# Value weighting in 64x32 TensorE tiles, and the second layer's transposed input made on VectorE

## The diff under test

The value weighting takes one matmul per head and graph: weights of 64 rows by 32 columns, 64 moving columns, and the two graphs write two different PSUM banks. `p_t` has no zero blocks any more and is made by one transpose of 128 partitions, where there were two of 64. The reads of `ps_y` by ScalarE and VectorE follow the new layout. The bank that held TensorE's transposes serves as the second bank of `ps_y`.

TensorE's transposes of layer 1's input are gone. In layer 0, VectorE transposes each finished output in blocks of 32x32 into `z_t`, and the sync engine stores it with four more DMAs into `hidden_t`, in a layout in which the four blocks of rows lie side by side; layer 1 loads from there. `x_t` of layer 0 is given in the same layout, and the copies `keep_xh` and `keep_xl` put it in order.

```diff
@@ sync engine
+            def store_zt(row):
+                for qd in range(QUADS):
+                    src = z_t[Q * qd:Q * qd + Q, :].rearrange("p (r k) -> p r k", r=HG)
+                    dst = hidden_t[bass.ds(row, P), qd * P:(qd + 1) * P].rearrange("(r p) k -> p r k", r=HG)
+                    sp.dma_start(dst, src).then_inc(zt_stored, LOADED)
...
+                if s.layer == 0:
+                    sp.wait_ge(zt_ready, s.count(1) + ZT_CREDIT)
+                    sp.sem_inc(passed, 1)
+                    store_zt(s.pair(0)[1])
@@ TensorE
-            def transpose_x(b):
-                for t in range(KT):
-                    last = nc.tensor.transpose(ps_t[:, t * P:(t + 1) * P], x_in[b][:, t * P:(t + 1) * P], idn[:])
-                last.then_inc(t_done, 1)
...
-                if s.has(AHEAD) and s.pair(AHEAD)[0] > 0:
-                    pe.wait_ge(ident_in, LOADED)
-                    pe.wait_ge(x_loaded[s.k % 4], s.ring(AHEAD, 4))
-                    pe.wait_ge(xt_kept, s.count(AHEAD))
-                    transpose_x(s.k % 4)
...
-                        last = nc.tensor.matmul(ps_y[DH * hh:DH * hh + DH, g * P:(g + 1) * P],
-                                                v_s[s.k % 2][:, DH * h:DH * h + DH],
-                                                p_t[:, c, :, :].rearrange("p b n -> p (b n)"),
-                                                start=True, stop=True)
+                        for b in range(2):
+                            rows = slice(b * NODES, (b + 1) * NODES)
+                            last = nc.tensor.matmul(ps_y[DH * hh:DH * hh + DH, b, g * NODES:(g + 1) * NODES],
+                                                    v_s[s.k % 2][rows, DH * h:DH * h + DH],
+                                                    p_t[rows, c, :], start=True, stop=True)
@@ ScalarE
             def keep_xh(par, p, src):
-                nc.scalar.copy(xt_h[par][:, :, p * P:(p + 1) * P],
-                               src[:].rearrange("p (t c) -> p t c", t=KT)).then_inc(xh_kept, 1)
+                nc.scalar.copy(xt_h[par][:, :, p * P:(p + 1) * P].rearrange("p t (q c) -> p t q c", q=QUADS),
+                               src[:].rearrange("p (q t c) -> p t q c", q=QUADS, t=KT)).then_inc(xh_kept, 1)
@@ VectorE
             def transpose_p(b):
-                for g in range(2):
-                    rows = slice(NODES * g, NODES * g + NODES)
-                    last = nc.vector.transpose(p_t[rows, :, g, :],
-                                               e_s[b][rows, :].rearrange("p (h c) -> p h c", h=H))
-                last.then_inc(pt_ready, 1)
+                nc.vector.transpose(p_t[:], e_s[b][:].rearrange("p (h c) -> p h c", h=H)).then_inc(pt_ready, 1)
...
+            def transpose_z(b):
+                nc.vector.transpose(z_t[:].rearrange("p (r t c) -> p t r c", r=HG, t=KT),
+                                    z_out[b][:].rearrange("p (t r c) -> p t r c", r=HG, t=KT)).then_inc(zt_ready, 1)
...
+                if s.layer == 0:
+                    dve.wait_ge(out_ready, s.count(0) + Z_CREDIT)
+                    dve.wait_ge(zt_stored, s.count(1, ZT_LOADED))
+                    transpose_z(1 - b)
```

More of the change, by code:

```diff
@@ L31 @@
 UNROLL = 2 * GROUP
+QUADS = P // Q
 LOOPS = PAIRS // UNROLL - 1
@@ L42, with gnn_kernel @@
 LOADED = 16
-def gnn_kernel(nc, x, x_t, adj, ident, eye, weights, out):
+def gnn_kernel(nc, x, x_t, adj, eye, weights, out):
     ctx = ExitStack()
@@ L58, in gnn_kernel @@
         hidden = nc.dram_tensor("hidden", [PAIRS * P, E], FP32, kind="Internal").ap()
+        hidden_t = nc.dram_tensor("hidden_t", [(PAIRS + 1) * P, E], FP32, kind="Internal").ap()
         sources = [x, hidden]
-        t_sources = [x_t, hidden]
         targets = [hidden, out]
@@ L73, in gnn_kernel @@
         b_p = sb("b_p", [P, LAYERS, E])
-        idn = sb("idn", [P, P])
         adj_i = sb("adj_i", [P, NODES], INT32)
@@ L89, in gnn_kernel @@
         e_s = [sb(f"e_s{b}", [P, H * NODES]) for b in range(2)]
-        p_t = sb("p_t", [P, H, 2, NODES])
+        p_t = sb("p_t", [P, H, NODES])
         y_h = sb("y_h", [P, E], FP32R)
@@ L94, in gnn_kernel @@
         z_out = [sb(f"z_out{b}", [P, E]) for b in range(2)]
+        z_t = sb("z_t", [P, E])
         red = sb("red", [P, H * HALVES])
@@ L108, in gnn_kernel @@
         ps_v = pb("ps_v", [P, E])
-        ps_t = pb("ps_t", [P, KT * P])
-        ps_y = pb("ps_y", [P, E])
+        ps_y = pb("ps_y", [P, 2, E])
         ps_z = pb("ps_z", [P, E])
-        ident_in = sem("ident_in")
         const_in = sem("const_in")
@@ L131, in gnn_kernel @@
         v_done = sem("v_done")
-        t_done = sem("t_done")
+        zt_blank = sem("zt_blank")
+        zt_ready = sem("zt_ready")
+        zt_stored = sem("zt_stored")
         s_done = sem("s_done")
@@ L154, in gnn_kernel @@
         out_ready = sem("out_ready")
-        V_CREDIT = YL_CREDIT = Z_CREDIT = 1
+        V_CREDIT = YL_CREDIT = Z_CREDIT = ZT_CREDIT = 1
+        ZT_LOADED = QUADS * LOADED
         SOFTMAX_STEPS = 4
@@ L226, in wait_qk_split, with y_of, rows_of @@
             eng.wait_ge(wq_low, layer + 1)
+        def y_of(ps):
+            return ps[:, :, 0:KT * NODES].rearrange("p b (g n) -> p g b n", g=KT)
+        def rows_of(y):
+            return y[:].rearrange("p (g b n) -> p g b n", g=KT, b=2)
         block = ctx.enter_context(nc.Block())
@@ L237, in load_x @@
             def load_x(layer, row, b):
-                sp.dma_start(x_in[b][:], t_sources[layer][bass.ds(row, P), :]).then_inc(x_loaded[b], LOADED)
+                if layer > 0:
+                    src = hidden_t[bass.ds(row + P, P), :]
+                else:
+                    src = x_t[bass.ds(row, P), :]
+                sp.dma_start(x_in[b][:], src).then_inc(x_loaded[b], LOADED)
+            def store_zt(row):
[3 more added lines that the diff above has]
+                    sp.dma_start(dst, src).then_inc(zt_stored, LOADED)
             def load_w_k(layer, half):
@@ L276, in _ @@
             sp.dma_start(x_res[0][:], sources[0][0:P, :]).then_inc(res_loaded[0], LOADED)
-            sp.dma_start(idn[:], ident).then_inc(ident_in, LOADED)
             wait_qk_split(sp, 0)
@@ L295, in slot @@
                     if layer > 0:
-                        sp.wait_ge(stored[s.k % 2], s.ring(LOAD - PAIRS, 2, 1))
+                        sp.wait_ge(zt_stored, s.count(LOAD - PAIRS + 3, ZT_LOADED))
                         sp.sem_inc(passed, 1)
@@ L316, in slot, with last_zt @@
                     load_w_rest(s.layer + 1)
-            run_slots(sp, slot, loops=LOOPS - 1)
+            def last_zt(layer):
+                sp.wait_ge(zt_ready, PAIRS + 1 + ZT_CREDIT)
+                store_zt(PAIRS * P)
+            run_slots(sp, slot, between=last_zt, loops=LOOPS - 1)
             for b in range(2):
@@ L432, in slot @@
                 pe.wait_ge(yl_kept, s.count(0) + YL_CREDIT)
+                pe.sem_inc(passed, 1)
                 for g in range(KT):
@@ L543, in keep_next_xh @@
                 k = s.k + plus
[L544 to L550, removed]
+                act.wait_ge(v_done, s.count(plus + 1))
+                act.wait_ge(x_loaded[k % 4], s.ring(AHEAD + plus, 4))
+                keep_xh((k // GROUP) % 2, k % GROUP, x_in[k % 4])
             def keep_tiles(s, tiles):
@@ L571, in slot @@
                 act.wait_ge(pv_done, s.count(1))
-                nc.scalar.copy(y_h[:], ps_y[:]).then_inc(yh_kept, 1)
+                nc.scalar.copy(rows_of(y_h), y_of(ps_y)).then_inc(yh_kept, 1)
                 if s.has(3):
@@ L626, in transpose_p @@
             def transpose_p(b):
-                for g in range(2):
-                    rows = slice(NODES * g, NODES * g + NODES)
-                    last = nc.vector.transpose(p_t[rows, :, g, :],
-                                               e_s[b][rows, :].rearrange("p (h c) -> p h c", h=H))
-                last.then_inc(pt_ready, 1)
+                nc.vector.transpose(p_t[:], e_s[b][:].rearrange("p (h c) -> p h c", h=H)).then_inc(pt_ready, 1)
             def keep_xl(par, p, src):
                 cols = slice(p * P, (p + 1) * P)
-                nc.vector.tensor_tensor(xt_l[par][:, :, cols], src[:].rearrange("p (t c) -> p t c", t=KT),
-                                        xt_h[par][:, :, cols].bitcast(FP32), ALU.subtract).then_inc(xt_kept, 1)
+                nc.vector.tensor_tensor(xt_l[par][:, :, cols].rearrange("p t (q c) -> p t q c", q=QUADS),
+                                        src[:].rearrange("p (q t c) -> p t q c", q=QUADS, t=KT),
+                                        xt_h[par][:, :, cols].bitcast(FP32).rearrange("p t (q c) -> p t q c", q=QUADS),
+                                        ALU.subtract).then_inc(xt_kept, 1)
+            def transpose_z(b):
+                nc.vector.transpose(z_t[:].rearrange("p (r t c) -> p t r c", r=HG, t=KT),
+                                    z_out[b][:].rearrange("p (t r c) -> p t r c", r=HG, t=KT)).then_inc(zt_ready, 1)
```

(29 more changed lines are left out.)

## What the kernel has to compute

```python
qkv = (x @ Wqkv + bqkv).reshape(b, n, 3, h, dh)      # b=128 graphs, n=64, h=16, dh=32
q, k, v = ...                                        # (b, h, n, dh)
mask = adj + eye(n) > 0
scores = where(mask, einsum('bhnd,bhmd->bhnm', q, k) / sqrt(dh), min)
y = einsum('bhnm,bhmd->bhnd', softmax(scores), v).reshape(b, n, e)
out = y @ Wproj + bproj
x = layernorm(x + out)                               # once per layer, two layers
```

## The kernel as it stood

| what | value |
|---|---|
| time, median of 3 (lowest, highest) | 1882.13 us (1878.47, 1887.28) |
| the profiled execution, its span | 1878.23 us, 1876.5 us |
| granted TensorE clock, mean | 0.992 |
| PE busy | 1782.4 us (95%), 14592 matmuls |
| DVE busy | 1615.1 us (86%) |
| ACT busy | 1140.5 us (61%) |
| POOL (GpSimd) busy | 679.6 us (36%) |
| chain of waits that ended last | PE 54%, DVE 22%, ACT 15%, issue 7% |

### Its profile

One profiled execution on the slowest core, in us unless ns is written; L12 is line 12 of the kernel. 1 busy time (PEld: TensorE's weight loads), 2 busy tenths in 40 slices (PEclk: granted clock), 3 DMA queues, 4 the chain that ended last, 5 costly groups with the idle time before them and its releaser, 6 DMA issues.

```text
span 1876.5 us, 39239 instructions
## 1 busy us (share of the span) xinstructions
PE 1782.4 (95%) x14592; PEld 1394.0 (74%) x14592; DVE 1615.1 (86%) x2318; ACT 1140.5 (61%) x1803; POOL 679.6 (36%) x779
## 2 busy tenths in 40 slices
PE   7899999999999999999989999999999999999985
PEld 5677777777777777777767777777777777777764
DVE  4888998888898888898888888888888888888987
ACT  5566666656656666665656656665666666566562
POOL 1333433433333333344453333333333333333333
PEclk9999999999999999999999999999999999999998
DMA  6111211111111111122211121111111112112111
GB/s 188 35 52 52 68 52 52 67 53 51 64 57 51 58 62 52 51 68 96 96 52 52 52 69 51 52 65 55 52 62 58 51 52 64 56 52 68 35 35 46
DMA packets 63834, 112.65 MB, mean 60 GB/s; under 512 B 8768, under 2 KB 10944, under 8 KB 63680
## 3 DMA queue, kind: packets, MB, share of 16 engines
q1 hardware_dynamic: 63680, 110.27, 17.8%
HBM read 76.69 MB, written 33.55 MB: 59 GB/s over the span
## 4 chain that ended last, share of the span: by engine, by line
PE 54%; DVE 22%; ACT 15%; issue 7%; DMA 0%; POOL 0%; SPq 0%; ACTq 0%; POOLq 0%; DVEq 0%
ACT e_s L488 11%; PE ps_qk L327 7%; PE ps_qk L329 7%; PE ps_qk L328 7%; PE ps_z L327 5%; DVE red_x L599 5%; PE ps_z L329 4%; PE ps_z L328 4%; PE ps_v L329 4%; PE ps_v L327 4%; PE ps_v L328 4%; DVE red L622 4%; DVE y_l L711 3%; PE ps_y L437 3%; DVE t_s L617 3%
## 5 line engine op out<-in xcount | busy, mean ns | idle before, releaser
L488 ACT ACTIVATE e_s<-t_s 32x512 f32<-32x512 f32 x1024 | 644.4, 629 | 392.5 <-DVE t_s L617 381.6
L327 PE MATMUL ps_qk<-xt_h,wqk_l 128*128 128x512 f32 x1024 | 417.2, 407 | 24.1 <-issue 13.2
L329 PE MATMUL ps_qk<-xt_h,wqk_h 128*128 128x512 f32 x1024 | 406.9, 397 | 0.0
L328 PE MATMUL ps_qk<-xt_l,wqk_h 128*128 128x512 f32 x1024 | 405.8, 396 | 0.0
L785 POOL TENSOR_SCALAR var_eps<-mean_var 128x1 f32<-128x1 f32 x128 | 29.7, 232 | 911.1 <-DVE mean_var L734 911.1
L742 POOL TENSOR_TENSOR e_s<-e_s,row_inv 128x1024 f32<-128x1024 f32 x128 | 253.0, 1976 | 199.2 <-DVE row_inv L624 199.2
L629 DVE STREAM_TRANSPOSE p_t<-e_s 64x1024 f32<-64x1024 f32 x256 | 316.4, 1236 | 4.2 <-POOL e_s L742 2.5
L327 PEld LDWEIGHTS ps_qk<-xt_h,wqk_l 128*128 128x128 f32 x1024 | 193.3, 189 | 90.2 <-issue 38.4
L327 PE MATMUL ps_z<-wp_h,y_l 128*128 128x512 f32 x512 | 213.3, 417 | 45.5 <-DVE y_l L711 40.8
L329 PEld LDWEIGHTS ps_qk<-xt_h,wqk_h 128*128 128x128 f32 x1024 | 193.5, 189 | 46.6
L328 PEld LDWEIGHTS ps_qk<-xt_l,wqk_h 128*128 128x128 f32 x1024 | 193.5, 189 | 42.9
(11 more groups left out here) (51 smaller groups left out, 2559.0 us busy)
## 6 DMA issues: line engine op xcount, KB each, us to landing
x_in<-x_t SPq DMA_DIRECT2D x64, 256.0 KB, 2.8
x_res<-x SPq DMA_DIRECT2D x64, 256.0 KB, 2.8
hidden<-z_out SPq DMA_DIRECT2D x64, 256.0 KB, 2.0
x_in<-hidden SPq DMA_DIRECT2D x64, 256.0 KB, 2.8
x_res<-hidden SPq DMA_DIRECT2D x64, 256.0 KB, 2.7
out<-z_out SPq DMA_DIRECT2D x64, 256.0 KB, 2.0
w_stage<-wqkv SPq DMA_DIRECT2D x4, 1024.0 KB, 7.4
w_stage<-wqkv SPq DMA_DIRECT2D x4, 512.0 KB, 4.4
```

The lines of the kernel that those rows point to most:

```text
L327: nc.tensor.matmul(ps, lhs_l(t), rhs_h(t), start=(t == 0), stop=False)
L328: nc.tensor.matmul(ps, lhs_h(t), rhs_l(t), start=False, stop=False)
L329: last = nc.tensor.matmul(ps, lhs_h(t), rhs_h(t), start=False, stop=(t == KT - 1))
L488: last = nc.scalar.activation(e[r_m:r_m + Q, :, nh, :], t[r_n:r_n + Q, :, mh, :], ACT.Exp, scale=SCALE)
```

## Measured

Run time went up by 1.3%.

The changed kernel takes 1908.64 us (median of 4 runs, 1907.15 to 1909.89), the kernel before 1883.93 us in the same comparison: a ratio of 1.0134, 95% interval 1.0106 to 1.0161. It is slower by 1.3%, about 25 us.

A forecast was written before the change was run, and what follows sets the result against it. The prediction took TensorE to bound the kernel where the change acts. From 1882 us, +100 (value weighting) - 34 (removed transposes) - 20 (VectorE's relief) = +46 us gave about 1928 us, range 1830 to 1957.

The forecast's parts named there:

- its own sum: Whole kernel: +100 for the value weighting, -34 for removed TensorE transposes, -20 for VectorE's relief, +46 us in all.
- Each weight load and matmul costs 22 to 27 ns, so 32 more cost about 100 us: Value weighting on TensorE: 32 more matmuls a slot cost 0.70 to 0.86 us, 90 to 110 us over 128 slots.
- The rival of the prediction: Value weighting: eight free tiles halve the spacing to about 13 ns, keeping 1.01 us; 1828 us; faster by over 0.5%: 0.28.
- The removed TensorE transposes give back 34 us: Layer 1's input transposes on TensorE: 0.53 us from start to next work, in 64 slots, 34 us saved.
- TensorE bounds the kernel: Stretch of layer 0: TensorE busy 193.75 of 200 us, VectorE 175.88, so TensorE's time for a slot counts.
- VectorE's relief gives back some 20 us: Projection's wait for y_l, 41 us: VectorE loses 158 us of softmax transposes, gains about 40; some 20 us may return.
- The further stores and longer patterns should stay off the path: Four further stores and longer copy patterns: claimed to stay off the path, with no cost in the sum.

## Afterwards

### Why the prediction was right in its direction and wrong in its reason

The prediction was 1928 us with a range of 1830 to 1957 us, slower as the likeliest. The kernel measured 1908.64 us against 1883.93 us, slower by 1.34% (1.06% to 1.61%). Time and sign were covered, but by luck: the cost that made the forecast slower does not exist, and the cost that made the kernel slower was not in the sum. With the tiles at the 19 us less that they measured, its own sum gives 1882 - 19 - 34 - 20 = 1809 us, which lies outside its range.

**The main cause of the outcome.** In the third slot of each group of four pairs, VectorE makes xt_l, the low part of the transposed input (a subtraction with both inputs in SBUF). It comes to lie behind the start of GpSimd's normalisation of the softmax and takes 1.71 us, not 0.69. Next in VectorE's order are y_l, the low part of the weighted values, which TensorE's projection waits for (1.56 us at that place, 109 us in the whole kernel where it was 41), and then the next pair's softmax. With one wait added, so that GpSimd's normalisation starts after xt_l, the changed kernel takes 1872.2 us: 36 us less, and 0.55% (0.30% to 0.79%) faster than the kernel before. The collision has two parents, both in the change. VectorE lost one of its two softmax transposes (1.24 us a slot). So GpSimd's bias sum comes earlier, no longer lies under VectorE's copies of the row sum (0.73 us in place of 1.49), and the normalisation starts 0.75 us ahead of xt_l, which is tied to TensorE, where the two started together. With the softmax transposed in two halves again, 158 us more work for VectorE, the changed kernel fell to 1886.9 us. And in layer 1 xt_l reads SBUF in place of PSUM; with the transposed-input part alone, xt_l took 2.45 us in 6 of layer 1's 14 such slots and layer 1's slot rose from 14.12 to 14.30 us.

**"Each weight load and matmul costs 22 to 27 ns, so 32 more cost about 100 us."** This step failed, and it was the one that made the forecast slower. 64 matmuls in 64x32 tiles take 0.86 us, about 10 ns apart; 32 in 128x32 tiles took 1.08 us. From start to next work it is 0.79 us in two slots of a group, 0.85 in a third, and 1.03 as before in the other, where it was 1.01. The value weighting became cheaper, by about 0.6 us for each group of four, 19 us of TensorE time in all. The spacing of 22 ns was taken from a window's end that cut a group of 32 scores after four records, and was a difference of two rounded numbers; it could not bear a price for each instruction. The rival of the prediction, that eight free tiles go at half the spacing (13 ns), was closer, and still too dear. Whether the eight tiles or the halved columns shorten the spacing was not tried apart. The rival's time, 1828 us, was not reached by any kernel.

**"The removed TensorE transposes give back 34 us."** They were removed, but not on a path that pays in full. With the transposed-input part alone the kernel took 1886.1 us, a ratio of 1.0012 (0.9994 to 1.0030): nothing was left of them. That kernel also carries the new work in layer 0 and the collisions in layer 1, so what the removal is worth by itself was not isolated. With both costs found here taken away (the normalisation held until xt_l is made, and the output transposes of layer 0 left out: 1858.0 us) the whole change gives 25 us, about half of the 34 + 19 us of TensorE work.

**"TensorE bounds the kernel."** In layer 1 it did: from 1200 to 1400 us, the chain of waits of the kernel before is 33% q/k matmuls, 20% projection, 20% v product, and 3% exponentials. In layer 0 a busy share of 97% hid another bound. The chain for 500 to 700 us, of the kernel before, by line:

```profile
by line: ACT e_s L488 17.8%; issue 13.2%; DVE red L622 6.7%; DVE red_x L599 6.4%; DVE t_s L617 5.6%; DVE row_max L615 5.5%; DVE t_s L606 5.1%; DVE y_l L711 4.7%; ACT xt_h L469 4.0%; PE ps_qk L327 4.0%; PE ps_qk L329 3.8%; PE ps_qk L328 3.7%
```

ScalarE's exponentials and VectorE's softmax steps around them form a loop: mask, maximum, subtraction, exponentials, sum, y_l, next mask. We read its period as what a slot of layer 0 lasts, with xt_l in it; the chain supports this, no run tests it by itself. After the change the chain of the whole kernel reads DVE 34%, PE 31%, ACT 21%, where it read PE 54%, DVE 22%, ACT 15%. In layer 1, too, the exponentials are now 14% of it, as much as the q/k matmuls (13%). On this reading, work added to the loop costs time whatever TensorE saves.

**"VectorE's relief gives back some 20 us."** The sign was wrong: 22 us were lost by it, as the changed kernel shows that transposes the softmax in two halves again (1886.9 in place of 1908.6 us). The prediction asked how long VectorE is busy, and not what starts earlier when it is less so.

**"The further stores and longer patterns should stay off the path."** Nearly right. Without layer 0's output transposes and stores the kernel took 1895.1 us, so the two cost 13.5 us, where the transposes add 45.8 us of VectorE work. Leaving them out and holding the normalisation gave 50.6 us together, against 13.5 + 36.4 one by one, so the costs add up. How the 13.5 us divide between transposes and stores was not tried. The layout of the copies costs nothing that shows: xt_l takes 0.69 us where GpSimd is quiet.

**The clock.** The mean granted TensorE clock fell from 0.992 to 0.985. A stretch at the lower of the two levels, 1.2 in place of 2.4 GHz, loses at most half its length, so the fall is worth at most (1905.6 x 0.015) - (1876.5 x 0.008) = 14 us if all of it lay on the path. It is not the main cause: between 250 and 830 us, at full clock in both traces, a slot of the changed kernel takes 14.52 us and one of the kernel before 14.20 us. How much of the rest it took was not isolated.

### What to carry to other kernels

When an engine is relieved, ask what it releases earlier and what that will meet: here a less loaded VectorE let GpSimd's work come sooner, GpSimd went ahead of a short VectorE step, and a wait of GpSimd for that step turned 1.3% slower into 0.55% faster. Two steps that start within 0.01 us of each other are a warning: a small change elsewhere decides which goes first. Before a VectorE operation of two inputs is moved from PSUM to SBUF, look at what GpSimd does at that moment. And read the chain of waits for each stretch, not for the whole kernel, before calling the busiest engine the bound.

### What the runs showed of the hardware

A VectorE subtraction with both inputs in SBUF and a GpSimd product in SBUF ran one after the other in these traces, but for some 0.1 us. Where xt_l came 0.01 us behind and lost, it took 2.45 us, which is GpSimd's 1.91 and 0.54; where it came 0.76 us behind, it ended 0.56 us after GpSimd; where it came 0.16 us ahead, it took 0.63 us and GpSimd 2.23 in place of 1.92. With starts within 0.02 us, either went first (6 of 14 against 8 of 14 in one trace). With one input in PSUM, xt_l took 0.69 us under a running GpSimd. The Trainium skill's page "SBUF — State Buffer", section "Who interferes with whom", says that a VectorE instruction with two SBUF inputs contends with a GpSimd instruction that reads SBUF, that the port pair they share is an exclusive lock, and that the order of issue decides who blocks; the traces agree where both inputs of xt_l lie in SBUF.

VectorE's four small copies red_x, of 32x32, were drawn out by GpSimd's bias sum as well. In the medians of the third slots they took 0.73 us where the bias sum ended at most 0.1 us after their start, 1.26 us where it ended 0.66 us after it, 1.49 us at 0.89 us, and 1.90 us at 1.49 us.

Matmuls of 64 columns in 64x32 tiles start about 10 ns apart, over groups of 64 with a weight load each; the next work starts 0.79 us after the first of them, 12 ns for each. The Trainium skill's page "TensorE: Matmul & The Clock Gate", section "Wait — 56ns, not 53.3ns?", says that the start-to-start time never falls below about 25 ns however few the columns. Here it did, by more than half; the measurement decides.
